# Two edge stages of a graph network: VectorE operands moved to PSUM, distances spread by DMA, source indices kept on chip

## What was changed

In both edge stages VectorE's wide instructions get one operand from PSUM, except the add of gathered rows and edges. The row of node numbers and the cap's constant lie in PSUM bank 7; the cap becomes a two-operand instruction; the scan reads its start values from PSUM, written there in place; the window product reads PSUM directly, since TensorE now adds "1 - end marks" and the picked products into one PSUM window, and ScalarE's copy and VectorE's add for it go. Distances reach all partitions by a broadcasting DMA (256 KB a batch) and no longer through three bf16 parts and a TensorE product, so GpSimd's splitting work before the gathers goes. Source indices are loaded once, and VectorE copies four columns of them into the gather's index tile, in place of one small DMA a batch. Batches that don't fit a window take the edge-by-edge path as before, with a slightly different preparation.

```diff
+        node_row, cap_column = bank[7][:, 0:P], bank[7][:, P:P + 1]
+
+        def one_hot(engine, tile, places):
+
+            return engine.tensor_tensor(rows(tile), node_row.unsqueeze(1).to_broadcast([P, T, P]),
+                                        places.rearrange("p a t -> p (a t)").unsqueeze(2).to_broadcast([P, T, P]), ALU.is_equal)
...
             def edges_0(s, u):
-                if live(s, 0, NB):
-                    wait(sp, g0_in[u], fills(s, u, 4, 64) - 64)
-                    sp.dma_start(idx[u][:], src_t[bass.ds(s, 1)].rearrange("a p t -> (a p) t")).then_inc(idx0_in[u], 16)
                 if live(s, 1, NB):
                     b, r = s - 1, (u - 1) % 4
-                    wait(sp, spread, b - 3)
-                    sp.dma_start(parts[r][:], dist_dram[bass.ds(b, 1)].rearrange("a k c -> (a k) c")).then_inc(dist_in[r], 16)
+                    wait(sp, squared, b - 3)
+                    sp.dma_start(spread[r][:], dist_rows[bass.ds(b, 1)].rearrange("a c -> (a c)").partition_broadcast(P)).then_inc(dist_in[r], 16)
...
-                    wait(sp, g1_in[r], fills(s, r, 4, 64) - 64)
-                    sp.dma_start(idx[r][:], src_t[bass.ds(s, 1)].rearrange("a p t -> (a p) t")).then_inc(idx1_in[r], 16)
...
-                    wait(act, spread, s + 1)
+                    wait(act, dist_in[u], fills(s, u, 4, 16))
                     wait(act, z1_done, s - 1)
-                    nc.scalar.activation(bf[k][:], bank[7][:], ACT.Square, bias=neg_mu[:]).then_inc(squared, 1)
+                    nc.scalar.activation(bf[k][:], spread[u][:], ACT.Square, bias=neg_mu[:]).then_inc(squared, 1)
...
-                    wait(act, win1, b + 1)
-                    wait(act, acc1, b - 1)
-                    nc.scalar.activation(win[k][:], bank[6 + k][:, P:2 * P], ACT.Copy, bias=1.0, scale=-1.0).then_inc(no_end, 1)
...
-                    wait(pe, dist_in[u], fills(s, u, 4, 16))
-                    wait(pe, squared, s)
-                    nc.tensor.matmul(bank[7][:], ones_bf[0:PARTS, :], parts[u][:], start=True, stop=True).then_inc(spread, 1)
...
-                    wait(pe, rest_done, b - 1)
+                    wait(pe, scanned, b - 1)
...
+                    window = bank[6][:, 0:P]
                     wait(pe, hot1, b + 1)
-                    wait(pe, acc1, b - 1)
-                    for t in range(T):
-                        nc.tensor.matmul(bank[6 + k][:, 0:P], scan_rows[k][:, t * P:(t + 1) * P],
-                                         hot[k][:, t * P:(t + 1) * P], start=(t == 0), stop=(t == T - 1))
-
+                    wait(pe, acc1, b)
+
+                    nc.tensor.matmul(window, ones_bf[0:1, :], ones_bf[0:1, :], start=True, stop=False)
                     halves = hot[k][:].bitcast(BF16).rearrange("p (t w two) -> p t w two", t=T, two=2)
                     for t in range(T):
-                        last = nc.tensor.matmul(bank[6 + k][:, P:2 * P], ones_bf[:], halves[:, t, :, 1],
-                                                start=(t == 0), stop=(t == T - 1))
+                        nc.tensor.matmul(window, minus_bf[:], halves[:, t, :, 1], start=False, stop=False)
+                    wait(pe, scan_copied, b + 1)
+                    for t in range(T):
+                        last = nc.tensor.matmul(window, scan_rows[k][:, t * P:(t + 1) * P],
+                                                hot[k][:, t * P:(t + 1) * P], start=False, stop=(t == T - 1))
                     last.then_inc(win1, 1)
...
+            V.tensor_copy(node_row, iota[:])
+            V.memset(cap_column, EXP_CAP)
...
                     wait(dve, exp_pair, s + 1)
                     z = logs(s, 0, u % 2)
-                    V.tensor_scalar(z, z, EXP_CAP, None, ALU.min).then_inc(cap_pair, 1)
+                    V.scalar_tensor_tensor(z, z, EXP_CAP, cap_column.to_broadcast([P, z.shape[1]]), ALU.min, ALU.min).then_inc(cap_pair, 1)
                 if live(s, 1, NB):
                     first = code_of(s - 1)
                 if live(s, 0, NB):
 
                     k = u % 2
                     wait(dve, g0_in[u], fills(s, u, 4, 64))
+                    V.tensor_copy(idx[u][:], src_i[:, bass.ds(s * T + 4 * T, T)]).then_inc(idx0_set, 1)
                     wait(dve, e_in[u], fills(s, u, 4, 16))
                     V.tensor_tensor(mb[k][:], ga[u][:], eb[u][:], ALU.add).then_inc(added, 1)
-                    V.tensor_tensor(rows(hot[k]), rows(iota), place[:, bass.ds(s, 1), :].rearrange("p a t -> p (a t)").unsqueeze(2).to_broadcast([P, T, P]),
-                                    ALU.is_equal).then_inc(hot0, 1)
+                    one_hot(V, hot[k], place[:, bass.ds(s, 1), :]).then_inc(hot0, 1)
...
+                V.tensor_copy(idx[u][:], src_i[:, u * T:(u + 1) * T]).then_inc(idx0_set, 1)
...
+                if live(s, 0, NB):
+                    wait(dve, g1_in[u], fills(s, u, 4, 64))
+                    V.tensor_copy(idx[u][:], src_i[:, bass.ds(s * T + 4 * T, T)]).then_inc(idx1_set, 1)
                 if live(s, 2, NB):
                     b, k = s - 2, u % 2
                     wait(dve, win1, b - 1)
-                    V.tensor_tensor(rows(hot[k]), rows(iota), end_place[:, bass.ds(b, 1), :].rearrange("p a t -> p (a t)").unsqueeze(2).to_broadcast([P, T, P]),
-                                    ALU.is_equal).then_inc(hot1, 1)
+                    one_hot(V, hot[k], end_place[:, bass.ds(b, 1), :]).then_inc(hot1, 1)
                 if live(s, 4, NB):
                     b, k, r = s - 4, u % 2, u % 4
 
                     def ready():
-                        wait(dve, no_end, b + 1)
+                        wait(dve, win1, b + 1)
                         wait(dve, acc1, b)
 
                     def window(columns):
-                        V.tensor_tensor(win[k][:], win[k][:], bank[6 + k][:, 0:P], ALU.add)
-                        dve.drain()
-                        return V.tensor_tensor(columns, columns, win[k][:], ALU.mult)
+                        return V.tensor_tensor(columns, columns, bank[6][:, 0:P], ALU.mult)
...
                     wait(dve, acc1, b - 3)
-                    V.tensor_tensor(start[r][:], bank[k][:], eb[r][:], ALU.mult).then_inc(start_done, 1)
+                    V.tensor_tensor(bank[k][:], bank[k][:], eb[r][:], ALU.mult).then_inc(start_done, 1)
                     V.tensor_tensor(rest[r][:], bank[2 + k][:], eb[r][:], ALU.mult).then_inc(rest_done, 1)
                     wait(dve, rest_done, b + 1)
                     wait(dve, scan_turned, b - 1)
 
-                    V.tensor_tensor_scan(scan[k][:], rest[r][:], start[r][:], 0.0, ALU.mult, ALU.add).then_inc(scanned, 1)
-
+                    V.tensor_tensor_scan(scan[k][:], rest[r][:], bank[k][:], 0.0, ALU.mult, ALU.add).then_inc(scanned, 1)
+
+            for u in range(4):
+                dve.wait_ge(g0_in[u], landed(NB, u, 4, 64))
+                V.tensor_copy(idx[u][:], src_i[:, u * T:(u + 1) * T]).then_inc(idx1_set, 1)
+            dve.wait_ge(b_norm, NG)
+            link(V.tensor_copy(node_row, iota[:]))
```

More of the change, by code:

```diff
@@ L40 @@
 ONSET, CUTOFF = 0.8, 1.0
-PARTS = 3
 EXP_LN_TABLES = 6
@@ L82, in program @@
     CH = NC // T
-    NQ = NB // 4
-    assert NB % UNROLL == 0 and CH <= B and NQ <= P
+    assert NB % UNROLL == 0 and CH <= B
     h0_dram = nc.dram_tensor("h0", (NN, P), F32, kind="Internal").ap()
@@ L88, in program @@
     x1_dram = nc.dram_tensor("x1_cols", (NG, P, B), F32, kind="Internal").ap()
-    dist_dram = nc.dram_tensor("dist_parts", (NB, PARTS, B), BF16, kind="Internal").ap()
     filt_dram = nc.dram_tensor("filtered_edges", (NB, P, B), F32, kind="Internal").ap()
@@ L106, in program @@
         ident = sb("ident", [P, P])
-        iota = sb("iota", [P, B])
+        iota = sb("iota", [P, P])
         ones = sb("ones", [P, P])
         ones_bf = sb("ones_bf", [P, P], BF16)
+        minus_bf = sb("minus_bf", [P, P], BF16)
         neg_mu = sb("neg_mu", [P, 1])
@@ L133, in program @@
         hot = [sb(f"hot{i}", [P, B]) for i in range(2)]
-        parts = [sb(f"dist_parts{i}", [PARTS, B], BF16) for i in range(4)]
+        spread = [sb(f"spread{i}", [P, B]) for i in range(4)]
         bf = [sb(f"basis{i}", [P, B]) for i in range(2)]
@@ L142, in program @@
         rest_rows, start_rows = mb, [sb(f"start_rows{i}", [P, B]) for i in range(2)]
-        rest, start = bf + y1, a1 + y2
+        rest = bf + y1
         by_node = y1 + y2
         scan, scan_rows = fo, [sb(f"scan_rows{i}", [P, B]) for i in range(2)]
-        win = [sb(f"window{i}", [P, P]) for i in range(2)]
+        src_i = sb("src_i", [P, NC + 4 * T], I32)
         idx = [sb(f"idx{i}", [P, T], I32) for i in range(4)]
@@ L161, in program @@
         base_i = sb("base_i", [P, NB], I32)
-        bad_n = sb("bad_n", [1, NB])
+        good = sb("good", [P, NB])
         first_in = sem("first_in")
@@ L190, in program @@
         gathers_due, edge_loops = sem("gathers_due"), sem("edge_loops")
-        idx0_in, e_in = sems("idx0_in", 4), sems("e_in", 4)
```

(70 more changed lines are left out.)

## The program it belongs to

```python
# layer 0
msg = jax.nn.relu(x[src] + edge_attr)
aggr = jax.ops.segment_sum(msg, dst, num_segments=N)
h = jax.nn.relu(((1.0 + eps) * x + aggr) @ W1 + b1)
return h @ W2 + b2

# layer 1
bf = jnp.exp(-gamma * (dist[:, None] - muk) ** 2)
bf = _ssp(bf @ W1 + b1)                  # softplus - log 2
bf = _ssp(bf @ W2 + b2)
cut = _smooth_cutoff(dist)[:, None]
msg = h[src] * edge_feat * bf * cut
node_h = jax.ops.segment_prod(msg, dst, num_segments=N)
return _ssp(node_h @ W3 + b3)
```

## Where the time went without the edit

| | |
|---|---|
| device time, median of 3 runs | 4846.39 us (4832.43 to 4854.59) |
| the profiled execution, its own time | 4840.93 us, span 4839.1 us |
| PE (TensorE), busy | 3349.8 us, 69% |
| DVE (VectorE), busy | 3419.1 us, 71% |
| ACT (ScalarE), busy | 3075.0 us, 64% |
| POOL (GpSimd), busy | 3635.6 us, 75% |
| DMA | 601.21 MB, mean 124 GB/s |
| chain that ended last | POOL 41%, DMA 26%, issue 22%, ACT 3%, PE 3%, DVE 3% |

### Its profile

The page is one execution under the profiler, slowest core; times in us unless marked ns, Lnnn a source line. Parts: engine busy times, 40 slices in busy tenths (PEclk is TensorE's granted clock), DMA queues, the critical chain, the costliest instruction groups (busy, mean ns, idle before and its releaser), DMA issues.

```text
span 4839.1 us, 90368 instructions
## 1 busy us (share of the span) xinstructions
PE 3349.8 (69%) x19078; PEld 2509.2 (52%) x19078; DVE 3419.1 (71%) x6193; ACT 3075.0 (64%) x7037; POOL 3635.6 (75%) x3403
## 2 busy tenths in 40 slices
PE   3878777887787777777856666566665666666665
PEld 2544444554444444444435555555555556556563
DVE  7777777777777777777776666666666666667666
ACT  5777777777777777777655555555555555555555
POOL 4777777777777777777457777777777777777775
PEclk9999999999999999999978888888888888888888
DMA  5545544555554555445543333333333333333334
GB/s 182 153 144 144 143 145 144 144 145 146 144 147 145 143 143 146 144 144 144 175 138 98 93 98 94 95 95 95 96 93 99 96 94 95 96 99 99 94 98 141
DMA packets 435745, 601.21 MB, mean 124 GB/s; under 512 B 197768, under 2 KB 199144, under 8 KB 435712
## 3 DMA queue, kind: packets, MB, share of 16 engines
q1 hardware_dynamic: 327504, 376.23, 25.6%
q0 software_dynamic: 108208, 224.66, 18.8%
HBM read 463.98 MB, written 136.54 MB: 124 GB/s over the span
## 4 chain that ended last, share of the span: by engine, by line
POOL 41%; DMA 26%; issue 22%; ACT 3%; PE 3%; DVE 3%; SPq 1%; POOLq 1%; ACTq 1%; DVEq 0%
POOL gathered L370 21%; POOL gathered L335 20%; DMA gathered<-h,idx 15%; DMA idx<-in_src_t 10%; PE bank L534 2%; ACT message L512 1%; ACT start_rows L510 1%; DVE basis L889 1%; SPq L304 0%; DMA gathered<-in_x_rows 0%; ACT message L408 0%; DMA edges<-x_cols 0%; DVE stats L681 0%; DVE newton L690 0%; POOLq L68 0%
## 5 line engine op out<-in xcount | busy, mean ns | idle before, releaser
L335 POOL DMA_INDIRECT gathered<-h,idx x1664 | 1776.1, 1067 | 560.7 <-issue 501.6
L370 POOL DMA_INDIRECT gathered<-h,idx x1664 | 1786.2, 1073 | 522.4 <-issue 461.8
L510 ACT ACTIVATE start_rows<-gathered,cut_start 128x128 f32<-128x128 f32 x1664 | 648.5, 390 | 1015.8 <-DMA gathered<-h,idx 1005.6
L534 PE MATMUL bank<-ident,start_rows 128*128 128x128 f32 x1664 | 348.9, 345 | 892.1 <-ACT message L512 892.1
L534 PE MATMUL bank<-ident,message 128*128 128x128 f32 x3428 | 617.2, 310 | 462.1 <-DVE acc L786 402.5
L534 PEld LDWEIGHTS bank<-ident,message 128*128 128x128 f32 x3428 | 456.1, 160 | 553.5 <-ACT message L436 484.0
L534 PEld LDWEIGHTS bank<-ident,start_rows 128*128 128x128 f32 x1664 | 224.5, 172 | 970.9 <-ACT message L512 704.2
L775 DVE TENSOR_TENSOR message<-gathered,edges 128x512 f32<-128x512 f32 x416 | 288.8, 694 | 599.3 <-DMA gathered<-h,idx 598.3
L512 ACT ACTIVATE message<-gathered,cut_rest 128x128 f32<-128x128 f32 x1664 | 641.9, 386 | 0.0
L431 ACT ACTIVATE logs<-logs 128x1024 f32<-128x1024 f32 (+1 forms) x418 | 440.0, 1053 | 184.5 <-DVE logs L767 184.4
L436 ACT ACTIVATE message<-message 128x512 f32<-128x512 f32 x416 | 262.0, 630 | 451.4 <-DVE message L775 449.1
(11 more groups left out here) (107 smaller groups left out, 5894.9 us busy)
## 6 DMA issues: line engine op xcount, KB each, us to landing
edges<-in_edge SPq DMA_DIRECT2D x416, 256.0 KB
filtered_edges<-filtered SPq DMA_DIRECT2D x416, 256.0 KB
edges<-filtered_edges SPq DMA_DIRECT2D x416, 256.0 KB
gathered<-h,idx POOLq DMA_INDIRECT x3328
idx<-in_src_t SPq DMA_DIRECT2D x832, 2.0 KB
h<-message SPq DMA_DIRECT2D x50, 256.0 KB, 2.1
dist_parts<-dist_parts SPq DMA_DIRECT2D x416, 3.0 KB
gathered<-in_x_rows SPq DMA_DIRECT2D x25, 256.0 KB, 2.7
```

Source lines behind the costliest of these rows:

```text
L335: pool.indirect_dma_start(out=ga[u][:, t * P:(t + 1) * P], out_offset=None, in_=h0_dram, in_offset=bass.IndirectOffsetOnAxis(ap=idx[u][:, ...
L370: pool.indirect_dma_start(out=ga[u][:, t * P:(t + 1) * P], out_offset=None, in_=h1_dram, in_offset=bass.IndirectOffsetOnAxis(ap=idx[u][:, ...
L510: nc.scalar.activation(start_rows[k][:, t * P:(t + 1) * P], ga[u][:, t * P:(t + 1) * P], ACT.Copy, scale=cut_start[:, bass.ds(s * T + t, 1)])
L534: last = nc.tensor.transpose(out_bank[:, t * P:(t + 1) * P], tile_of(t), ident[:])
```

## Timing with the edit

Change in run time: -7.0%.

The change took the kernel from 4840.94 us (median of 4 runs, the three above and one more, 4832.43 to 4854.59) to 4503.35 us (median of 4, 4497.8 to 4505.75). The ratio is 0.9299, 95% interval 0.9273 to 0.9324. The profiled executions have spans of 4839.1 and 4502.0 us, 337 us apart.

What follows compares the result with a forecast made beforehand. GpSimd's gathers, lengthened by waits for VectorE instructions without PSUM operands, were taken to bound both edge stages. Savings of 191 and 104 us less charges of 15 and 4 us gave -276 us: 4,570 us, range 4,470 to 4,700.

Steps and rivals of the forecast that it cites:

- The gathers are the pace, and the lengthening is the wait for VectorE's SBUF operands: Both edge stages: undisturbed gathers need 5.02 us a batch; waits for VectorE instructions without PSUM operand add 0.47 and 0.49 us.
- Second stage 5.51 to about 5.05 us a batch, 191 us: Second edge stage: no wide VectorE instruction without PSUM operand remains, saving 0.46 us a batch over 416 batches, 191 us.
- First stage to about 5.24 us, 104 us, the add left at 0.2 us a batch: First edge stage: 5.49 falls to about 5.24 us a batch, saving 104 us; the unchanged add still costs about 0.2 us.
- The longer cap puts the loop of VectorE and ScalarE just at the gathers' pace: First edge stage: cap grows from 0.68 to 1.28 us, filling ScalarE's 0.61 us wait for the add.
- 15 us for a later start and 4 us for 109 MB more: Charges: 15 us for gathers starting later (indices loaded ahead, copies behind cutoff work), 4 us for traffic from spreading distances.
- The way to slower: First edge stage: longer cap and later transfers make a 6.2 us loop, ending near 4,950 us; slower given 0.08.
- its 295 us in the stages: Both edge stages: savings from VectorE operands moved to PSUM, 191 us in the second and 104 us in the first.

## Looking back

### Why the prediction came out inside its range, and which terms were off

4,570 us was forecast, 4,470 to 4,700; 4503.35 us was measured. The gain was 338 us where 276 were forecast.

**Main cause.** GpSimd's gathers set the pace of both edge stages, and a gather waits for VectorE instructions whose operands all lie in SBUF. With the change the gathers were 368 us shorter in sum (3562.3 to 3194.5 us busy). The two stages got shorter by just that (2282.2 to 2130.0 us and 2292.1 to 2076.3 us), and a later start of both gave 32 us back. Most of it is the place of one operand: with the scan, the one-hot and the cap reading SBUF alone again, all three together, 249 of the 368 us of gathers and 251 of the profile's 337 us came back. One at a time, the scan put back cost 150 us, the one-hot 91.5, the cap 36. The other 86 us of the gain did not hang on these operands; they are taken up below.

**"The gathers are the pace, and the lengthening is the wait for VectorE's SBUF operands": right, and finer than stated.** The prediction read this from two gathers of the trace of before. The runs show two kinds of wait. An instruction with two SBUF operands (add, one-hot, scan) that runs when a gather starts holds it to its own end, and the gather ends 0.75 to 0.84 us after that; across the gather's end it does no harm (0.94 us). The one-operand cap of 0.68 us, all in SBUF, holds a gather at both places; met near the end, the gather finished 0.12 us after the cap. The Trainium skill's page "SBUF — State Buffer", section "Who interferes with whom", says that a VectorE instruction with two SBUF inputs contends with a GpSimd instruction that reads SBUF and not with one that only writes, and that between GpSimd and one in a 2-port mode whoever issues first holds the shared ports for its whole instruction and the other is blocked. The traces agree that a gather which starts during such an instruction waits for its end, and the 0.12 us after the cap's end stands beside the page's "blocked until DVE-end + ~115 ns" (section "A bandwidth-pool intuition that's wrong"). They differ on the whole instruction: a cap that began 0.25 us into a gather took its usual 0.69 us, and the gather, though first, waited; only VectorE's index copies that began later in a gather waited for the gather's end (the last point of this document). That the gathers are held at their start because they read their indices there, and that the cap ran in a 2-port mode, no run here shows.

**"Second stage 5.51 to about 5.05 us a batch, 191 us": right, undersized.** It measured 4.991 us and 216 us. The gathers fell back to 0.944 us (0.961 at most), which with 0.304 us of issue makes 4 x 1.248 = 4.99. The forecast kept the 0.956 us of before and 0.03 us of remaining trouble, and there was none.

**"First stage to about 5.24 us, 104 us, the add left at 0.2 us a batch": right in kind, undersized.** It measured 5.120 us and 152 us. The add cost 0.13 us a batch: with an operand of the add in PSUM too (the edge features left out) the stage ran at 4.991 us, the second stage's pace. The rest is mostly the shorter gather again.

**"The longer cap puts the loop of VectorE and ScalarE just at the gathers' pace": no bound was seen.** The forecast took ScalarE's slack from one wait of 0.61 us for the add; over the whole stage of before that wait was 449.1 us in 416 batches, 1.08 us each:

```profile
L436 ACT ACTIVATE message<-message 128x512 f32<-128x512 f32 x416 | 262.0, 630 | 451.4 <-DVE message L775 449.1
```

The cap took 1.21 us against a forecast of 1.28, and with the add's operand in PSUM too, at 4.991 us a batch, ScalarE was still idle before its ReLU for 35 us in 1,000. With the short cap back the kernel took 4546 us, 43 us more by the medians: the 0.5 us that VectorE saves is off the path, the gathers that it meets are on it.

**"15 us for a later start and 4 us for 109 MB more": the first was too small, the second not seen.** The first gather came 13.9 us later and the time between the stages grew by 17.8 us. Most of both is the on-chip indices: with the index transfers back the gathers began 19.9 us earlier and the time between the stages was 15.8 us shorter. DMA moved 203 GB/s in place of 144 in the first stage, and the stage ran at the gathers' pace all the same once the add's operand was in PSUM. No run shows a cost of the 109 MB.

**The way to slower, a first stage of 6.2 us a batch from the longer cap and later landings, did not come**, as the two points before show: ScalarE waited for spread distances once, 5.2 us in all.

**Not foreseen: part of the gain is timing and not place, and that made up for an oversized term.** The forecast laid all of its 295 us in the stages on the operands; putting the scan's, the one-hot's and the cap's back returned 249, and 86 us of the whole gain remained. That the gain came out above the forecast and not below it is in part luck. The same operands lengthened the gathers less: by 123 us in place of 188 in the first stage. Index copies alone, added to the kernel before, cut the first stage's gathers from 1776 to 1678 us; with those copies out, the three operands in SBUF and only the spread distances and the single window product left, the span was 4764 us, 75 under the kernel before. Some 27 to 38 us may be the shorter undisturbed gather: its shortest was 948 ns before, 947 with the index copies alone, 940 in every kernel with spread distances (0.008 x 3328 = 27 us), and its median fell by 11 to 12 ns (38 us). Which of the parts that these kernels share shortens it was not tried and stays open, and so does which of them moves VectorE's instructions away from the gathers beside the copies.

### What to carry to other kernels

Where GpSimd issues gathers back to back and sets the pace, look in the timeline for gathers that are longer than the median and for the VectorE instruction that ran at their start: that they end a fixed time after it is the sign. Then move an operand of the instructions that the gathers meet to PSUM, even if the instruction gets longer, as long as VectorE keeps slack. And measure each part alone: here the on-chip indices cost 47 us inside a change that gained 338.

### What the runs showed that was not expected

- A faster VectorE instruction cost time: the cap took 0.68 us in SBUF alone against 1.21 us with a PSUM operand, and with the faster one the kernel was 43 us slower.
- Lengthenings don't add up. Three operands cost 150, 91.5 and 36 us alone and 251 us together, and VectorE's index copies gained 44 us beside the operands of before and cost 47 us beside those of after.
- Writing the scan's start values into PSUM in place cost VectorE little: the product took 0.698 us (0.692 before), the scan 1.22 us (1.226).
- The wait goes the other way too. VectorE's copies of the indices, from SBUF to SBUF, took 0.17 us as a rule; of the 840 in the kernel after, 240 that began 0.51 to 0.74 us into a gather took 0.20 to 0.42 us and ended with the gather. One in the first stage began 0.68 us into a gather, took 0.25 us and ended 0.02 us before the gather did.
